# The second layer's mixer (a diagonal state space model) computed in chunks of sixteen tokens

**Profiler page.** The page is one execution under the profiler, slowest core; times in us unless marked ns, Lnnn a source line. Parts: engine busy times, 40 slices in busy tenths (PEclk is TensorE's granted clock), DMA queues, the critical chain, the costliest instruction groups (busy, mean ns, idle before and its releaser), DMA issues.

```text
span 12425.6 us, 139805 instructions
## 1 busy us (share of the span) xinstructions
PE 9322.9 (75%) x38094; PEld 4917.2 (40%) x38094; DVE 8840.9 (71%) x23183; ACT 6949.5 (56%) x15135; POOL 6941.6 (56%) x5848
## 2 busy tenths in 40 slices
PE   1565667566745656359989989898999889898987
PEld 1251222222213113225545545454555445554545
DVE  3633899789983884777777777777777777777762
ACT  0211544354431002148777877788788778777784
POOL 3000777577750000057777777777777777777671
PEclk9955788778875777579999999999999999999996
DMA  0000333233320000022222222222222222222220
GB/s 20 8 17 3 113 119 124 82 116 119 126 75 11 14 7 9 1 58 64 60 65 60 67 57 63 59 63 59 61 64 58 64 56 65 58 64 60 61 58 19
DMA packets 538617, 723.65 MB, mean 58 GB/s; under 512 B 412866, under 2 KB 420593, under 8 KB 503386
## 3 DMA queue, kind: packets, MB, share of 16 engines
q0 software_dynamic: 168448, 338.54, 10.2%
q1 hardware_dynamic: 369418, 376.55, 9.8%
HBM read 697.87 MB, written 8.42 MB: 57 GB/s over the span
## 4 chain that ended last, share of the span: by engine, by line
PE 32%; DVE 10%; ACT 7%; issue 4%; DVEq 4%; ACTq 0%
PE l3m_acc L2580 7%; PE l3m_O L2551 6%; PE l3m_S L2535 4%; PE l3m_DX L2570 4%; PE l3m_T L2542 3%; PE l3m_S L2570 2%; ACT l3m_spread L2676 2%; DVEq L2883 2%; ACT l3m_prob L2707 2%; DVE l3m_hot L2885 1%; DVE l3m_nmax L2966 1%; PE l3m_DX L2571 1%; PE l3m_T L2500 1%; ACT l3m_probT L2716 1%; ACT l3m_W L2728 1%
## 5 line engine op out<-in xcount | busy, mean ns | idle before, releaser
L2475 POOL DMA_INDIRECT l3m_got<-in_l_table,l3m_row x5120 | 5029.8, 982 | 1843.6 <-issue 1079.1
L2676 ACT ACTIVATE l3m_spread<-l3m_got,l3m_weight 128x128 f32<-128x128 f32 x5120 | 2444.0, 503 | 19.6 <-DVE l3m_kv L2955 16.1
L2580 PE MATMUL l3m_acc<-l3m_W,l3m_values 128*128 128x512 f32 x3072 | 1675.9, 628 | 199.0 <-ACT l3m_W L2728 194.1
L1325 POOL TENSOR_TENSOR m_mul<-m_st,m_wide_c 128x2048 f32<-128x2048 f32 x256 | 1158.4, 4525 | 432.2 <-DVE m_st L1598 426.4
L2716 ACT ACTIVATE l3m_probT<-l3m_T 128x512 f32<-128x512 f32 (+3 forms) x1280 | 689.1, 538 | 626.0 <-PE l3m_T L2542 618.8
L1391 PE MATMUL m_W<-m_mul,tower_ident 128*128 128x512 f32 (+1 forms) x1536 | 807.7, 644 | 133.5 <-POOL m_mul L1325 78.0
L2551 PEld LDWEIGHTS l3m_O<-l3m_vo_g,l3m_probT 128*128 128x128 f32 x5440 | 733.5, 198 | 235.9 <-ACT l3m_probT L2716 171.8
L2542 PEld LDWEIGHTS l3m_T<-tower_ident,l3m_prob 128*128 128x128 f32 x4352 | 532.8, 149 | 680.9 <-issue 553.0
L2551 PE MATMUL l3m_O<-l3m_vo_g,l3m_probT 128*128 128x64 f32 x5440 | 749.5, 279 | 59.9 <-ACT l3m_probT L2716 59.9
L2707 ACT ACTIVATE l3m_prob<-l3m_S,l3m_nmax 128x1024 f32<-128x1024 f32 (+7 forms) x768 | 651.9, 854 | 251.6 <-DVE l3m_nmax L2966 251.4
L2542 PE MATMUL l3m_T<-tower_ident,l3m_prob 128*128 128x128 f32 x4352 | 757.8, 292 | 9.9 <-ACT l3m_vo_g L2697 5.7
(11 more groups left out here) (696 smaller groups left out, 19394.6 us busy)
## 6 DMA issues: line engine op xcount, KB each, us to landing
m_wide_c<-l1a_c SPq DMA_DIRECT2D x256, 1024.0 KB, 4.6
l3m_got<-in_l_table,l3m_row POOLq DMA_INDIRECT x5120
l3m_values<-in_l_table SPq DMA_DIRECT2D x288, 256.0 KB
l0i_img<-in_l_x SPq DMA_DIRECT2D x4, 1024.0 KB, 8.1
l2r_x<-l2a_hT SPq DMA_DIRECT2D x8, 512.0 KB, 5.4
qp_inw<-in_q_inw SPq DMA_DIRECT2D x1, 2336.0 KB, 8.1
l_kept<-l0t_xt,l0t_row POOLq DMA_INDIRECT x128, 2.2
l1a_c<-m_listf SPq DMA_DIRECT2D x16, 128.0 KB, 4.8
```

Source lines behind the costliest of these rows:

```text
L1325: pool.tensor_tensor(mul[:, k % 2], st[:, k % 2], wide_c[:, k % CRING], ALU.mult).then_inc(multiplied, 1)
L2475: pool.indirect_dma_start(got[:, unit % GOT, j, :], None, table, bass.IndirectOffsetOnAxis(ap=row[:, unit // QUAD % RING, unit % QUAD, j:j ...
L2580: pe.matmul(acc[:], values[:, tile, :], W[:], start=(tile == 0), stop=(tile == TILES - 1)).then_inc(blended, 1)
L2676: copy = act.activation(spread[:, unit % 2, :, j], got[:, unit % GOT, j, :], ACT.Copy, scale=weight[:, g % RING, t, j:j + 1])
```

**Starting point.**

| what | value |
|---|---|
| time, median of 3 runs | 12374.88 us (12367.07 to 12375.91) |
| profiled execution: its time / its span | 12427.32 us / 12425.6 us |
| busy share of the span, TensorE (PE) | 75% |
| busy share, VectorE (DVE) | 71% |
| busy share, ScalarE (ACT) / GpSimd (POOL) | 56% / 56% |
| mean granted TensorE clock | 0.858 |
| VectorE's scans of this mixer, busy | 553.3 us, 128 of 4402 ns |

**Computes.**

```python
def _L2_attn_ref(x, A, Bv, C, M, M_phi_plus, M_phi_minus):
    K = 24
    def _lds(xs, A, Bv, C, M):            # xs: one row of 2048 tokens for each sequence and channel
        def step(h, xt):
            h = h * A[None, :] + xt[:, None] * Bv[None, :]
            return (h, h @ C)
        _, ys = jax.lax.scan(step, h0, xs.T)
        ys = jnp.transpose(ys, (1, 0, 2))
        M2 = M[:, :, 0]                    # 48 x 8
        shifts = jnp.stack([jnp.pad(xs, ((0, 0), (j, 0)))[:, :L] for j in range(KX)], axis=-1)
        return ys + jnp.einsum('nlj,oj->nlo', shifts, M2)
    ...
    U = _lds(xr, A, Bv, C, M)
    ...
    spectral_plus = jnp.einsum('blkd,kde->ble', U[:, :, :K, :], M_phi_plus)
    spectral_minus = jnp.einsum('blkd,kde->ble', U[:, :, K:, :], M_phi_minus)
    return spectral_plus + spectral_minus
...
h = h + _L2_attn_ref(_layernorm(h, axis=-1), ...)
```

**Modification.** The loop over tokens is cut into chunks of 16. Products with powers of the decays give what each chunk adds to every state at its end (`Z`); VectorE scans over the 127 chunk borders instead of 2047 tokens, with the sixteenth power of the decay. From the states at a chunk's start, TensorE makes the outputs of its first 8 tokens (`state` times `out_w`) and of its last 8 (`later`, the same states times the eighth power). What tokens of one chunk give each other, and the 7 taps that reach back over the border, are products of `hT` with `near`. Partitions now hold 64 states x 2 halves of the channels, and each output tile holds 128 chunks x 8 tokens x 64 channels. Per sequence TensorE has 16 products of 512 columns for `Z`, 12 of together 4608 columns for `near`, 4 of together 1024 columns for the border and 64 of 512 columns for the states. The result goes through DRAM to come back with tokens on partitions. The loop is unrolled, in one scope, and the loads of a shifted copy of `hT` are made once, in `l2m`.

```diff
--- before.py
+++ after.py
@@ -1702,131 +1702,233 @@
 HS = ST // 2
 TP = TAPS // 2 + 1
 FIL = HS + 2 * TP
-GE = 12
-HALF = SEQ // 2
+SPAN = 16
+CHUNKS = SEQ // SPAN
+SIDES = P // SPAN
+DH = D // 2
+LOWER = SPAN // 2
+REACH = TAPS - 1
+KE = 22
 
 def l2_attn(nc, A, h, ident, dram):
...
     with Scope(nc, "l2a") as s0:
...
+        hn, hT = s0.sb("hn", [P, NT, D]), s0.sb("hT", [P, TOK])
+        out_w, near = s0.sb("out_w", [P, DH, LOWER, D]), s0.sb("near", [P, SPAN + REACH, D])
+        into, power = s0.sb("into", [P, SIDES, ST]), s0.sb("power", [P, SPAN + 1])
+        norm_turn(nc, "l2an", h, hn, ident, hT[0:D])
+        lds_weights(nc, A, ident, hT, out_w, near, into, power)
+        lds_chunks(nc, h, hn, hT, out_w, near, into, power, dram("l2a_y", (B, SEQ, D)))
+def lds_weights(nc, A, ident, hT, out_w, near, into, power):
+    with Scope(nc, "l2m") as s:
...
+        W, K, turned = s.ps("W", [P, DH, D]), s.ps("K", [P, -(-D // KE), CH]), s.ps("turned", [P, ST])
...
+        @block.sync
+        def _(sp):
+            sp.dma_start(cm[:], A["l2a_cm"]).then_inc(row_in, 16)
+            sp.dma_start(bv[:], A["l2a_bv"].broadcast_to((SK, ST))).then_inc(row_in, 16)
+            for i in range(2):
+                sp.dma_start(arow[:, i * HS:(i + 1) * HS], decay[i * D:i * D + 1, :].broadcast_to((SK, HS))).then_inc(row_in, 16)
+            for i in range(4):
+                sp.dma_start(power[i * HS:(i + 1) * HS, 1:2],
+                             decay[i % 2 * D:i % 2 * D + 1, :].rearrange("o j -> j o")).then_inc(col_in, 16)
+            sp.dma_start(phi[:], A["l2a_phi"]).then_inc(phi_in, 16)
+            for b in range(B):
+                sp.dma_start(hT[D:P, b * SEQ:(b + 1) * SEQ - 1], hT[0:D, b * SEQ + 1:(b + 1) * SEQ]).then_inc(moved, 16)
+            sp.wait_ge(moved, 16 * B)
+        @block.vector
+        def _(dve):
+            dve.memset(power[:, 0:1], 1.0)
+            dve.wait_ge(row_in, 64)
+            dve.tensor_tensor(grown[:, 0].rearrange("o (a s) -> o a s", a=2), cm[:, :, 0:HS],
+                              bv[:].rearrange("o (a s) -> o a s", a=2), ALU.mult).then_inc(scaled, 1)
+            dve.tensor_tensor(aa[:, 0], arow[:], arow[:], ALU.mult)
+            dve.wait_ge(col_in, 64)
+            dve.tensor_tensor(power[:, 2:3], power[:, 1:2], power[:, 1:2], ALU.mult)
...
+            dve.tensor_tensor(grown[:, 8:16], grown[:, 0:8], bm(aa[:, 2], 8), ALU.mult)
+            dve.tensor_copy(back[:], bm(power[0:ST, SPAN - 1::-1], SIDES)).then_inc(raised, 1)
...
+            dve.tensor_reduce(taps[:, 0, 0:SPAN], grown[:], AX, ALU.add)
...
+            dve.wait_ge(backed, 1)
+            dve.tensor_tensor(into[:], bm(turned[:], SIDES), bc(side[:], ST), ALU.mult)
+            dve.wait_ge(based, 4)
+            for i in range(1, 5):
+                dve.tensor_scalar(out_w[:, :, i, :], out_w[:, :, 0, :], power[:, i:i + 1], None, ALU.mult)
+            dve.wait_ge(neared, 1)
+            for g in range(-(-D // KE)):
+                n = min(KE, D - g * KE)
+                dve.tensor_copy(near[:, :, g * KE:g * KE + n],
+                                K[:, g, 0:n * (SPAN + REACH)].rearrange("p (e f) -> p f e", f=SPAN + REACH))
+        @block.scalar
+        def _(act):
+            act.wait_ge(raised, 1)
+            for g in range(4):
+                act.wait_ge(widened, g + 1)
+                act.activation(out_w[:, 8 * g:8 * g + 8, 0, :], W[:, 8 * g:8 * g + 8, :], ACT.Copy,
+                               scale=power[:, 1:2]).then_inc(based, 1)
+            act.drain()
+            for i in range(5, LOWER):
+                act.activation(out_w[:, :, i, :], out_w[:, :, 0, :], ACT.Copy, scale=power[:, i:i + 1])
+        @block.tensor
+        def _(pe):
+            pe.wait_ge(scaled, 1)
+            pe.wait_ge(phi_in, 16)
+            for g in range(4):
+                for i in range(2):
+                    last = pe.matmul(W[i * D:(i + 1) * D, 8 * g:8 * g + 8, :], grown[:, 0, :],
+                                     phi[:, i * DH + 8 * g:i * DH + 8 * g + 8, :], start=True, stop=True)
+                last.then_inc(widened, 1)
+            pe.wait_ge(raised, 1)
+            pe.transpose(turned[:], back[:].rearrange("s c j -> s (c j)"), ident[0:ST, 0:ST]).then_inc(backed, 1)
+            pe.wait_ge(tapped, 1)
+            for e in range(D):
+                for i in range(2):
+                    at = e % KE * (SPAN + REACH)
+                    last = pe.matmul(K[i * D:(i + 1) * D, e // KE, at:at + SPAN + REACH], phi[:, :, e], taps[:, i, :],
+                                     start=True, stop=True)
+            last.then_inc(neared, 1)
+def lds_chunks(nc, h, hn, hT, out_w, near, into, power, y_dram):
+    h_b = h[:].rearrange("p (b t) d -> p b t d", b=B)
+    with Scope(nc, "l2r") as u:
+        state, later = u.sb("state", [P, DH, CHUNKS + 1]), u.sb("later", [P, DH, CHUNKS])
+        past = u.sb("past", [P, B, LOWER // 2, CHUNKS])
+        y, back = u.sb("y", [P, SPAN * D]), u.sb("back", [P, TPB, D])
+        Z, Y = u.ps("Z", [P, 4, CH]), u.ps("Y", [P, 2, 2, CH])
...
+        @block.sync
+        def _(sp):
+            for b in range(B):
+                sp.wait_ge(cleared, b + 1)
+                sp.dma_start(y_dram[b].rearrange("(c i) d -> c (i d)", i=SPAN), y[:]).then_inc(stored, 16)
+                sp.wait_ge(stored, 16 * (b + 1))
+                if b:
+                    sp.wait_ge(added, b)
+                sp.dma_start(back[:], y_dram[b].rearrange("(t p) d -> p t d", p=P)).then_inc(returned, 16)
+        @block.tensor
+        def _(pe):
+            for b in range(B):
+                for c in range(SIDES):
+                    k = b * SIDES + c
+                    if k >= 4:
+                        pe.wait_ge(taken, k - 3)
+                    for i in range(2):
+                        last = pe.matmul(Z[i * D:(i + 1) * D, k % 4, :], into[:, c, :],
+                                         hn[:, b * TPB:(b + 1) * TPB, i * DH:(i + 1) * DH], start=True, stop=True)
+                    last.then_inc(ended, 1)
+                if b >= 2:
+                    pe.wait_ge(cleared, b - 1)
+                for g in range(LOWER):
+                    now = hT[:, b * SEQ + 2 * g:(b + 1) * SEQ:SPAN]
                     for half in range(2):
+                        lo, hi = max(2 * g, half * LOWER), (half + 1) * LOWER
+                        if lo < hi:
+                            pe.matmul(Y[:, b % 2, half, (lo - half * LOWER) * D:CH], now,
+                                      near[:, lo - 2 * g:hi - 2 * g, :].rearrange("p f e -> p (f e)"),
+                                      start=(g == 0), stop=False)
+                pe.wait_ge(zeroed, 1)
+                pe.wait_ge(shifted, b + 1)
+                for g in range(LOWER // 2):
+                    first = LOWER - 2 - 2 * g
+                    pe.matmul(Y[:, b % 2, 0, 0:(REACH - first) * D], past[:, b, g, :],
+                              near[:, SPAN + first:, :].rearrange("p f e -> p (f e)"), start=False, stop=False)
+                for d in range(DH):
+                    pe.wait_ge(run, b * DH + d + 1)
+                    w = out_w[:, d].rearrange("p i e -> p (i e)")
+                    pe.matmul(Y[:, b % 2, 0, :], state[:, d, 0:CHUNKS], w, start=False, stop=(d == DH - 1))
+                    if d % 8 == 0:
+                        pe.wait_ge(lifted, b * DH // 8 + d // 8 + 1)
+                    last = pe.matmul(Y[:, b % 2, 1, :], later[:, d, :], w, start=False, stop=(d == DH - 1))
+                last.then_inc(mixed, 1)
+        @block.scalar
+        def _(act):
+            for b in range(B):
+                seen = hT[:, b * SEQ:(b + 1) * SEQ].rearrange("p (c i) -> p i c", i=SPAN)
+                act.activation(past[:, b, :, 1:CHUNKS], seen[:, LOWER:SPAN:2, 0:CHUNKS - 1], ACT.Copy).then_inc(shifted, 1)
+            for b in range(B):
+                if b:
+                    act.wait_ge(mixed, b)
+                for c in range(SIDES):
+                    k = b * SIDES + c
+                    act.wait_ge(ended, k + 1)
+                    act.activation(state[:, :, 1 + c:CHUNKS + 1:SIDES], Z[:, k % 4, :].rearrange("p (t d) -> p d t", d=DH),
+                                   ACT.Copy).then_inc(taken, 1)
+                for g in range(DH // 8):
+                    act.wait_ge(run, b * DH + 8 * g + 8)
+                    act.activation(later[:, 8 * g:8 * g + 8, :], state[:, 8 * g:8 * g + 8, 0:CHUNKS], ACT.Copy,
+                                   scale=power[:, LOWER:LOWER + 1]).then_inc(lifted, 1)
+                act.wait_ge(mixed, b + 1)
+                if b:
+                    act.wait_ge(stored, 16 * b)
+                for half in range(2):
+                    last = act.activation(y[:, half * CH:(half + 1) * CH], Y[:, b % 2, half, :], ACT.Copy)
+                last.then_inc(cleared, 1)
+        @block.vector
+        def _(dve):
+            def add(b):
+                dve.wait_ge(returned, 16 * (b + 1))
```

(77 more changed lines are left out.)

**Predicted.** It took VectorE to bound the mixer before and TensorE after: setup 45, products 330, lower clock 10 and end 17 sum to 402 us against 690 us, 288 us less, giving 12087 us, between 12050 and 12150 us eight times in ten.

**Effect.** Change in run time: -2.6%.

The kernel after takes 12043.62 us (median of 4 runs, 12037.48 to 12071.92) where the kernel before takes 12375.4 us on the same chip. The ratio is 0.9737, 95% interval 0.972 to 0.9754: 332 us less. The forecast was 12087 us, between 12050 and 12150 us, so the direction was right and the time lies 6 us under the range.

What follows compares the result with a forecast made beforehand.

Steps and rivals of the forecast that it cites:

- one price for all products: TensorE's work in the four sequences: 364 units of 512 columns, two passes each, about 330 us at the full clock.
- The price of a pass: TensorE's pass of 512 columns: 0.46 us at the full clock, 0.85 us just after a pause at the lower one.
- The 10 us added for stretches at the lower clock: Addition to TensorE's 330 us for stretches at the lower clock, small as dense slices showed the clock digit at 9.
- The feared rival: TensorE at the lower clock throughout: 622 us of products, about 12385 us, no faster; within 0.2% got 0.02, slower 0.01.
- Setup and end: Mixer's setup 45 us, longer than the old 34.8 us; evicting, storing, reading back and adding the last sequence 17 us.
- The bound before: Mixer of the kernel before: bound by VectorE, with 128 scans of 4402 ns, 553.3 us.
- the move of the bound to TensorE: Mixer after the change: scans fall to about 11 us per sequence, VectorE drops out and TensorE takes over.
- evictions and scans hide: In each sequence scans lead the products by 11 units on near and border, and Z has four buffers.
- the 655 us of the old loop: Loop over sequences in the kernel before: a period of 163.8 us, so four take 655 us.

**Why the direction was right and the time came out lower.**

**What caused the gain.** The kernel before was bound by VectorE in this mixer: 128 scans of 4402 ns, 553 us. Cutting the scans to 127 borders leaves 40.5 us on VectorE, all of it hidden: with scans over two borders only, the four sequences took 290.9 us instead of 291.4 us. TensorE now bounds, with 291.4 us of products without a gap. In the profiles this half, from its normalization to the next, fell from 719.4 us to 373.3 us. Of these 346 us, 59 us are the loop's overhead, since unrolling the old algorithm with its scans kept gave 660.7 us; 287 us are the net gain of the chunks.

**The step that failed: one price for all products.** The forecast counted TensorE's work as 4 x 91 = 364 units of 512 columns and gave each, whatever the shape of its weights, 0.91 us (330 us in all). Of the 364 units, 64 make the chunk sums and have weights of only 64 columns, and they alternate between the lower and the upper 64 output partitions. Such neighbours run at the same time. They took 31.0 us, 6 us of which at the lower clock, where the forecast had 64 x 0.91 = 58 us: 27 us too much, the largest single error. Issuing the same products in fours for each half of the partitions brought them to 47.4 us, and there single passes start 0.43 us apart, so the pairing and not the width of the weights is the cause. With these 27 us taken off, the forecast of 12087 us would have been 12060 us, inside its range. The shape was in the diff, in the output slices of the products. The Trainium skill describes this in "TensorE: Matmul & The Clock Gate", section Part 3: products with few weight columns, placed at different columns of the array by where their outputs start, can run concurrently. The traces agree, with two passes for each 0.43 us.

**The price of a pass.** The forecast took 0.45 to 0.46 us from the kernel before, whose moving operand took every second element. The new operands are adjacent, and a pass takes 0.43 us. Changing only this in the old kernel moved the distance from 0.45 us to 0.43 us. On the other 300 units the trace gives 291.4 - 31.0 = 260 us where the forecast had 272 us: 12 us. All of it comes from the 256 state products (220 us where the forecast had 232); the 44 units on `near` and the border took 40 us, as forecast.

**The clock.** The 10 us added for stretches at the lower clock were not needed. The granted clock was 0.53 in the first 6 us of the products and 1.00 in the next 285 us, a loss of 3 us, which is already in the 31.0 us above. The feared rival, TensorE at the lower level throughout as in the neighbouring slices, did not come. In the old kernel TensorE paused between the products of one scan and the next, by 0.5 to 2.25 us (196.4 us over 120 scans, 1.6 us on average), and was granted 0.8 on average; here it never paused.

**Setup and end.** Estimated at 45 and 17 us, they took 41.2 and 10.5 us. The 17 us had been one estimate without parts; in the trace the last eviction takes 1.1 us, the store to DRAM 2.6 us, the load of these 512 KB 4.2 us and the addition 1.2 us. Together the two terms were 10 us too high. All terms add up: 27 + 12 + 10 + 10 = 59 us, and the forecast for the mixer, 402 us, was 59 us above the 343.1 us of the trace.

**Why the total missed by less.** The mixer's forecast was 59 us too high, the kernel's only 43 us (12087 against 12043.6). The medians differ by 332 us, not by the 346 us of this half; a repeat of both kernels gave 348.6 us. The 14 us between are within the noise, as the 95% interval of the first comparison goes from 304 to 347 us. Single executions do scatter by this much: two profiles of the old kernel had 3929.8 and 3901.0 us ahead of this half. So it was luck that the miss of the kernel's time came out smaller than that of the mixer's. The forecast of 288 us less was too small in either comparison.

**What was right.** The bound before, the move of the bound to TensorE, that evictions and scans hide, and the 655 us of the old loop all stood. So the way in which the time moves was right; what was off were terms of the sum, the largest because it left out that narrow products overlap. The new bound was also tested by making it lighter: with the state products as three bf16 passes on split operands (0.215 us each, in place of two float32 passes of 0.43 us) the four sequences took 237.7 us in place of 291.4 us, and the kernel 11992.5 us, where the kernel after took 12032.6 us on that chip. With one such pass in place of three, which leaves out the lower parts, it took 135 us, with 6.7 us of waits before the state products, 6.1 of them for VectorE.

**What to carry to other kernels.**

When a change moves the bound to TensorE, price every product by its own shape: the number of weight columns, the output partitions of its neighbour in program order, and the step of the moving operand, before they are added up as equal units. Price the new stream at its own density too; a clock read from an old stream with pauses says little about one without. When TensorE bounds float32 products and the other engines are idle, splitting operands in two bf16 parts and summing three products trades their idle time for a quarter of TensorE's time on these products (3 x 0.215 against 2 x 0.43 us). Here that was 40 us of the kernel. The product of the two lower parts is left out.

**What the runs showed of the hardware that was not expected.**

- Two passes of 512 columns with weights of 64 columns ran in 0.43 us when their outputs lay in different halves of the partitions, and one by one, 0.43 us apart, when they lay in the same half.
- Such passes did not always start in program order. Where four products for the lower half stood ahead of four for the upper half, the first upper product's second pass was the eighth to start and not the tenth, beside lower passes that stood ahead of it. How far TensorE looks ahead was not tried.
- A moving float32 operand with a step of two elements took 0.45 us for each pass of 512 columns, an adjacent one 0.43 us, both at the full clock. At the lower clock, in the same kernel, a strided pass took 0.85 us, so there no such cost is seen against 2 x 0.43.
- The granted clock stayed at 0.50 through 7.1 us of eight wide products and the 18.8 us of narrow ones behind them in the setup, although TensorE is shown busy without a gap, and so it did in the old setup's 18.95 us of narrow products. In the kernel after:

```profile
3950.00:3962.00 12.00, 12.00 (x167) 11.98 (x166) 0.00 (x0) 0.03 (x1) 0.00 (x0) 0.50 0.01 1
```

Why it stayed there was not tried.
